# A sequence shared by two cores: cut moved from chunk 8 to chunk 11 of 16, with a program of its own for each core

**Profiler page.** One profiled execution on the slowest core, in us unless ns is written; L12 is line 12 of the kernel. 1 busy time (PEld: TensorE's weight loads), 2 busy tenths in 40 slices (PEclk: granted clock), 3 DMA queues, 4 the chain that ended last, 5 costly groups with the idle time before them and its releaser, 6 DMA issues.

```text
span 3973.6 us, 56381 instructions; the slowest of 8 cores (3896.0 to 3973.6 us)
## 1 busy us (share of the span) xinstructions
PE 2582.9 (65%) x12789; PEld 1501.5 (38%) x12789; DVE 3091.1 (78%) x1963; ACT 2207.8 (56%) x5038; POOL 2964.7 (75%) x1620
## 2 busy tenths in 40 slices
PE   4354554445435376877787877788787866867870
PEld 3243332333323243444444544455453422433430
DVE  1778988889889895979889898898989998542226
ACT  2577676777767764555565655656565553210215
POOL 0889999999999995868778887888888886021003
PEclk7787776677767687989888988899898988988995
DMA  7753646736444265673746637476441422214977
GB/s 155 188 172 127 179 126 178 170 111 179 133 147 141 58 179 98 156 149 82 165 119 142 165 92 182 103 161 162 101 139 51 112 79 84 77 72 169 324 253 254
DMA packets 197729, 569.52 MB, mean 143 GB/s; under 512 B 21624, under 2 KB 87928, under 8 KB 175248
## 3 DMA queue, kind: packets, MB, share of 16 engines
q1 hardware_dynamic: 164736, 433.44, 35.5%
q0 software_dynamic: 32656, 132.36, 17.2%
HBM read 529.25 MB, written 154.14 MB: 172 GB/s over the span
## 4 chain that ended last, share of the span: by engine, by line
DVE 28%; PE 21%; issue 20%; DMA 12%; POOL 9%; ACT 7%; another core or an unknown queue 1%; DVEq 1%; ACTq 0%; SPq 0%; POOLq 0%
DVE PP L1030 13%; DVE hb L1030 10%; POOL hb L575 8%; PE PP L784 7%; PE PP L769 4%; DMA RA<-wbd 3%; DMA RA<-wbx 3%; PE PP L739 3%; DVE hb L1036 2%; PE PP L1265 2%; DMA ys<-r 2%; PE PP L1159 2%; PE PP L1216 1%; ACT PP L899 1%
## 5 line engine op out<-in xcount | busy, mean ns | idle before, releaser
L575 POOL TENSOR_TENSOR hb<-du,bcl 128x1020 f32<-128x1020 f32 x1024 | 2375.1, 2347 | 226.9 <-PE PP L784 225.9
L1030 DVE TENSOR_TENSOR_SCAN hb<-PP,hb 128x1024 f32<-128x1024 f32 x608 | 1374.6, 2282 | 223.9 <-POOL hb L575 132.2
L784 PE MATMUL PP<-hb,sid 128*128 128x512 f32 x2048 | 1017.7, 635 | 188.8 <-ACT PP L932 88.7
L899 ACT ACTIVATE PP<-dring,negA 128x1020 f32<-128x1020 f32 x1024 | 1124.7, 1098 | 2.0 <-issue 1.4
L1030 DVE TENSOR_TENSOR_SCAN PP<-PP,hb 128x1024 f32<-128x1024 f32 x416 | 951.3, 2287 | 120.5 <-ACT hb L920 119.4
L769 PE MATMUL PP<-xib,RA 128*128 128x256 bf16 x4096 | 582.3, 306 | 342.1 <-ACT dring L843 126.3
L769 PEld LDWEIGHTS PP<-xib,RA 128*128 128x128 bf16 x4096 | 435.9, 109 | 533.5 <-issue 445.9
L784 PEld LDWEIGHTS PP<-hb,sid 128*128 128x128 f32 x2048 | 391.3, 206 | 607.7 <-issue 602.5
L739 PE MATMUL PP<-xb,RA 128*128 128x256 bf16 x3072 | 452.8, 311 | 142.6 <-DMA RA<-wbx 57.8
L1036 DVE TENSOR_TENSOR hb<-PP,bcl 128x1024 f32<-128x1024 f32 x416 | 509.6, 1225 | 43.3
L739 PEld LDWEIGHTS PP<-xb,RA 128*128 128x128 bf16 x3072 | 340.4, 112 | 303.0 <-issue 226.0
(11 more groups left out here) (157 smaller groups left out, 1882.7 us busy)
## 6 DMA issues: line engine op xcount, KB each, us to landing
RA<-wbd SPq DMA_DIRECT2D x120, 1024.0 KB, 7.1
RA<-wbx SPq DMA_DIRECT2D x184, 512.0 KB, 4.2
bcl<-bc_hbm SPq DMA_DIRECT2D x128, 256.0 KB, 8.4
wre<-Wre POOLq DMA_DIRECT2D x16, 2048.0 KB, 17.1
RA<-wbc SPq DMA_DIRECT2D x120, 256.0 KB, 3.0
ys<-r SPq DMA_DIRECT2D x48, 512.0 KB
xs<-g SPq DMA_DIRECT2D x26, 768.0 KB, 7.3
bcl<-bc_hbm SPq DMA_DIRECT2D x128, 128.0 KB, 6.7
```

Source lines behind the costliest of these rows:

```text
L575: ge.tensor_tensor(ct3(hb[st % NB][:])[:, :, 1:TA], ct3(du[q % 2][:])[:, :, 1:TA], bcl[n][:, 1:TA].rearrange("p (o t) -> p o t", o=1) .bro ...
L784: mm = te.matmul(YB[:, zb * 512:(zb + 1) * 512], sid128[:], hb[st % NB][:, zb * 512:(zb + 1) * 512], start=False, stop=(n == NST - 1), ski ...
L899: se.activation(out=ct3(dec[b])[:, :, 1:TA], in_=ct3(d_of(q))[:, :, 1:TA], func=AF.Exp, scale=negA[:, n:n + 1]).then_inc(s_dA, 1)
L1030: ve.tensor_tensor_scan(out=hout, data0=dec[b], data1=hb[st % NB][:], initial=0.0, op0=ALU.mult, op1=ALU.add).then_inc(s_scan, 1)
```

**Timings so far.**

| | before |
|---|---|
| median of 3 runs (lowest to highest) | 3996.28 us (3979.71 to 3999.19) |
| the profiled execution's own time | 3975.2 us |
| span of the profiled slowest core (core 1) | 3973.6 us |
| spans of the eight cores | 3959.6, 3973.6, 3946.5, 3967.5, 3899.0, 3921.6, 3927.7, 3896.0 us |
| granted TensorE clock, mean per core | 0.825 to 0.831 |
| busy: VectorE / GpSimd / TensorE / ScalarE | 3091.1 (78%) / 2964.7 (75%) / 2582.9 (65%) / 2207.8 us (56%) |
| busy share of the DMA engines, queues 1 and 0 | 35.5% and 17.2% |

**Task.**

```python
def attn(x, ...):
    xi, res = jnp.split(x @ W_in, 2, axis=-1)
    xi = _silu(causal_depthwise_conv4(xi) + conv_b)
    Bm, Cm = jnp.split(xi @ W_xproj, 2, axis=-1)
    delta = softplus(xi @ W_dt + b_dt)
    # per position i:  h = h * exp(d_i * A) + d_i * B_i * u_i ;  y_i = sum_n(h * C_i)
    _, ys = lax.scan(step, h0, xs)
    y = (ys + xi * D_param) * _silu(res)
    return y @ W_out
def ffn(u, ...):
    s = softmax(u @ centroids.T + expert_biases)   # top 2 of 16
    routed = sum over the chosen e of g_e * (u @ Wr[e].T + br[e])
    shared = (sum_e u @ Ws[e].T + sum(bs)) / 2
    return u + routed + shared
x = _layernorm(x + attn(x)); x = _layernorm(x + ffn(x))
```

**Change tried.** The sequence is cut at chunk 11. A core loads a number and branches on it, on each engine, to one of two complete programs, both generated by the same code from PK (prefix chunks), NK (chunks in all), RB (rows of an expert block) and QT (the quarter at which the conversion of the tail's weights to bf16 begins). The first has no prefix, 11 own chunks and then a tail of 22 tiles; it stops after chunk 10. The second has a prefix of 11 chunks, 5 own ones and a tail of 10 tiles with blocks of 256 rows. With no prefix the residual product of chunk 0 is in the lead-in, and the products of chunk 1 are placed later in chunk 0. In the tail, the shared-expert product of tile t-9 now follows the output projection of tile t. A buffer of the tail holds 14 of up to 22 base tiles: with 22, 8 tiles go to HBM and come back at the end. The rows to be cleared are copied from a block of zeros in HBM.

```diff
+class Cut:
+    def __init__(self, PK, NK, RB, QT):
+        self.PK, self.NK, self.RB, self.QT = PK, NK, RB, QT
+        self.NT = (NK - PK) * TA // 128
+        self.NBLK = (2 * self.NT * 128 - NEXP) // RB + NEXP
+        self.NTHR = self.NT * 128 // RB + 1
+FIRST = Cut(0, KCUT, 384, 9)
+SECOND = Cut(KCUT, KALL, 256, 20)
...
-    bas = [basb[:, t * D:(t + 1) * D] for t in range(NT)]
+    bas = lambda t: basb[:, t % NBAS * D:(t % NBAS + 1) * D]
...
+        for t in range(NT):
+            PRODUCTS += [("o", t), ("s", t - SHLAG)] if t >= SHLAG else [("o", t)]
+        PRODUCTS += [("s", t) for t in range(NT - SHLAG, NT)]
...
 def bc_step(k):
-    return 38 if k + 1 >= PK else 30 + shift(k)
+            if k + 1 >= PK:
+                return 49 if k == 0 else 38
+            return 30 + shift(k)
 def stage_at(k, s):
+            if k < 0 and is_real(0) and s >= 46 and s % 2 == 0 and s < 62:
+                out.append(("rs", 0, (s - 46) // 2))
...
+            if PK == 0:
+                cast_u(0, 0)
+                cast_u(0, 1)
+                for p in range(8):
+                    cast_weights(("rs", 0, p))
...
-                    tail_weights(q - 4 * PK - 1)
+                    tail_weights(q - cut.QT)
...
+            def store_base(t):
+                sy.wait_ge(s_b2, t + 1)
+                if t >= 4:
+                    sy.wait_ge(s_bst[t % 4], 16 * (t // 4))
+                sy.dma_start(out=base_hbm[t * 128:(t + 1) * 128, :], in_=bas(t)).then_inc(s_bst[t % 4], 16)
...
+    first, second = programs(FIRST), programs(SECOND)
+    def on_vector_engine(ve):
+        ve.wait_ge(s_sel, 16)
+        with ve.register("share_dve") as r:
+            ve.reg_load(r, seli[0:1, 0:1])
+            with ve.If_lt(r, 1):
+                first["dve"](ve)
+            with ve.Else():
+                second["dve"](ve)
...
-            xv = np.concatenate([np.zeros((TH, D), np.float32), x[b, 0:TH]], 0)
-            fl = np.zeros((128, 1), np.float32)
+        m["sel"] = np.full((1, 1), j, np.uint32)
```

More of the change, by code:

```diff
@@ L17 @@
 TV = 4096
-TH = 2048
 TA = 256
-NK = TV // TA
-PK = TH // TA
+KALL = TV // TA
+KCUT = 11
 QC = 4
@@ L30 @@
 EPS = 1e-5
-NT = TH // 128
-RB = 384
-NBLK = (2 * TH - NEXP) // RB + NEXP
 NFIX = 16
-NTHR = TH // RB + 1
-NKT = NEXP + NTHR + NBLK
 SW = 20
 NPRE = 8
-NCLR = NBLK + 2 * (NBLK - NFIX)
+NXT = 8
+NBAS = 14
+NU2T = 12
+SHLAG = 9
 NX = 3
@@ L47 @@
 ND = 6
+DEPTH = {"x": NX, "cv": NCV, "dt": NDT}
 POOL_N = (1, 6, 11)
+class Cut:
[6 more added lines that the diff above has]
+SECOND = Cut(KCUT, KALL, 256, 20)
+NTM = max(c.NT for c in (FIRST, SECOND))
+NBM = max(c.NBLK for c in (FIRST, SECOND))
+NKT = max(NEXP + c.NTHR + c.NBLK for c in (FIRST, SECOND))
+XROWS = max(c.NBLK * c.RB for c in (FIRST, SECOND))
+ZROWS = max(c.RB for c in (FIRST, SECOND))
 class Seq:
@@ L110, in weight_of @@
[L110 to L145, removed]
@@ L148 @@
[L148 to L169, removed]
 def build_nc():
@@ L178, in build_nc @@
     xT = dm("xT", [D, TV], F32)
-    flag = dm("flag", [128, 1], F32)
+    sel = dm("sel", [1, 1], I32)
     W_inx = dm("W_inx", [16, 128, 2 * 8 * 128], F32)
@@ L191, in build_nc @@
     bs = dm("bs", [2, D], F32)
-    xN = dm("xN", [TH, D], F32)
+    xN = dm("xN", [TV, D], F32)
     id128f = dm("id128f", [128, 128], F32)
@@ L201, in build_nc @@
     wbd = dm("wbd", [8, 128, 2 * CT * 128], BF16, spk)
-    g_sp = dm("g_sp", [NK, 128, CT * TA], BF16, spk)
-    bc_hbm = dm("bc_hbm", [NK, 32, TA], F32, spk)
-    b0_hbm = dm("b0_hbm", [NK, NST], F32, spk)
+    g_sp = dm("g_sp", [KALL, 128, CT * TA], BF16, spk)
+    bc_hbm = dm("bc_hbm", [KALL, 32, TA], F32, spk)
+    b0_hbm = dm("b0_hbm", [KALL, NST], F32, spk)
     wob = dm("wob", [128, CT * D], BF16, spk)
@@ L208, in build_nc @@
     wsb = dm("wsb", [128, 8 * D], BF16, spk)
-    xs = dm("xs", [NBLK * RB, D], BF16, spk)
-    ys = dm("ys", [NBLK * RB, D], F32, spk)
-    o = dm("o", [TH, D], F32, "ExternalOutput")
+    xs = dm("xs", [XROWS, D], BF16, spk)
+    ys = dm("ys", [XROWS, D], F32, spk)
+    zb16 = dm("zb16", [ZROWS, D], BF16, spk)
+    zb32 = dm("zb32", [ZROWS, D], F32, spk)
+    base_hbm = dm("base_hbm", [(NTM - NBAS) * 128, D], F32, spk)
+    o = dm("o", [NTM * 128, D], F32, "ExternalOutput")
     sb = lambda n, s, t: es.enter_context(nc.sbuf_tensor(n, s, t))
@@ L221, in build_nc @@
     ebt = sb("ebt", [128, NEXP], F32)
+    seli = sb("seli", [1, 1], I32)
     PP = es.enter_context(nc.psum_tensor("PP", [128, 4096], F32))
@@ L259, in build_nc @@
     wslot_e = sid_t[0:3]
-    basb = sb("basb", [128, NT * D], F32)
-    bas = [basb[:, t * D:(t + 1) * D] for t in range(NT)]
-    r1 = sb("r1", [128, 8192], F32)
+    basb = sb("basb", [128, NBAS * D], F32)
+    bas = lambda t: basb[:, t % NBAS * D:(t % NBAS + 1) * D]
+    r1 = sb("r1", [128, NTM * 512], F32)
     u2b = r1[:].bitcast(BF16)
+    yg = [[r1[:, 2048 * i + 1024 * k:2048 * i + 1024 * (k + 1)] for k in range(2)] for i in range(4)]
     xblk = [r1[:, 1536 * i:1536 * (i + 1)].bitcast(BF16) for i in range(2)]
@@ L266, in build_nc @@
     yo = [r1[:, 4608 + 1024 * i:5632 + 1024 * i] for i in range(3)]
-    r2 = sb("r2", [128, 8192], F32)
-    u2T = r2[:].bitcast(BF16)
-    yg = [[r2[:, 2048 * i + 1024 * k:2048 * i + 1024 * (k + 1)] for k in range(2)] for i in range(4)]
+    u2Tb = sb("u2T", [128, NU2T * D], BF16)
+    u2T = lambda t, k: u2Tb[:, t % NU2T * D + k * 128:t % NU2T * D + (k + 1) * 128]
     onef = sb("onef", [128, NEXP], F32)
@@ L275, in build_nc @@
     bsp = [r1[0:2, 4608 + 512 * i:5120 + 512 * i].bitcast(BF16) for i in range(3)]
[L276 to L283, removed]
+    st = sb("st", [128, NTM * SW], F32)
+    oh = [sb(f"oh{k}", [128, NTM * NEXP], F32) for k in range(2)]
+    msk = sb("msk", [128, NTM * NEXP], BF16)
+    gat = sb("gat", [128, NTM * NEXP], BF16)
+    msum = sb("msum", [128, (NTM + 3) // 4 * NEXP], BF16)
+    gT = sb("gT", [NEXP + 6, NTM * 128], BF16)
+    gts = [sb(f"gts{k}", [128, NTM], F32) for k in range(2)]
+    rnk = sb("rnk", [128, NTM * NEXP], F32)
     scs = sb("scs", [128, 64], F32)
@@ L288, in build_nc @@
     mx = sb("mx", [128, 12], F32)
-    ms4 = [sb(f"ms4{g}", [128, NEXP], F32) for g in range(4)]
+    ms4 = [sb(f"ms4{g}", [128, NEXP], F32) for g in range((NTM + 3) // 4)]
     cnt = sb("cnt", [128, NEXP], F32)
@@ L293, in build_nc @@
     sexc = sb("sexc", [128, NEXP], F32)
[L294 to L298, removed]
+    tb1 = RA[:, 0:NBM * NEXP]
+    posf = [sb(f"posf{k}", [128, NTM], F32) for k in range(2)]
+    posi = [sb(f"posi{k}", [128, NTM], I32) for k in range(2)]
+    wif = sb("wif", [128, NBM], F32)
+    widx = sb("widx", [128, NBM], I32)
     nblki = sb("nblki", [1, 1], I32)
@@ L373, in build_nc @@
     s_gt1 = S("s_gt1")
-    s_xt = [S(f"s_xt{i}") for i in range(NT)]
+    s_xt = [S(f"s_xt{i}") for i in range(NXT)]
+    s_sel = S("s_sel")
+    s_zt = S("s_zt")
+    s_bst = [S(f"s_bst{i}") for i in range(4)]
     s_gl = [S(f"s_gl{i}") for i in range(2)]
@@ L388, in build_nc @@
     s_ex = S("s_ex")
-    s_sel = S("s_sel")
+    s_pick = S("s_pick")
     s_msum = S("s_msum")
@@ L416, in build_nc @@
     wbf = {"x": wbx, "cv": wbc, "dt": wbd}
[L417 to L431, removed]
@@ L983, in dve_front @@
-    def dve_front(ve):
-        ve.memset(xr3[:, :, 0:3], 0.0).then_inc(s_halo, 1)
-        ve.wait_ge(s_bits, 1)
-        for i in range(3):
-            ve.memset(ct3(dec[i])[:, :, 0:1], 0.0).then_inc(s_init, 1)
-        ve.memset(carry[:], 0.0).then_inc(s_init, 1)
-        ve.memset(zero4[:], 0.0).then_inc(s_init, 1)
-        ve.memset(g_b[0][:], 0.0).then_inc(s_init, 1)
-        ve.memset(ones[:], 1.0).then_inc(s_idn, 1)
-        ve.wait_ge(s_const, 64)
-        ve.tensor_copy(ident[:], sid128[:]).then_inc(s_idn, 1)
-        def diagonals(p):
-            if p >= NCV:
-                ve.wait_ge(s_mm, USE[("cv", 0, p - NCV)] + 1)
-                ve.wait_ge(s_wst["cv"][p % NCV], 16 * (p // NCV))
-            for i in range(8):
-                ve.tensor_scalar(wcv[p % NCV][:, i * 128:(i + 1) * 128], sid128[:],
-                                 cwt[:, 8 * p + i:8 * p + i + 1], None, ALU.mult).then_inc(s_diag, 1)
-        diagonals(0)
-        diagonals(1)
-        ve.wait_ge(s_expA, 1)
-        ve.tensor_scalar_mul(negA[:], negA[:], -1.0).then_inc(s_negA, 1)
-        for p in range(2, 8):
-            diagonals(p)
-        def combine(q):
-            qd, r = q % 4, q - 4 * PK
-            ve.wait_ge(s_ya, NST * (r + 1))
-            ve.wait_ge(s_sr, r + 1)
-            if r >= 2:
-                ve.wait_ge(s_gst[r % 2], 16 * (r // 2))
-            if r == 0:
-                ve.wait_ge(s_xz, 16 * NCLR)
-            ve.tensor_tensor(g_b[r % 2][:], YB, quarter(sres, qd), ALU.mult).then_inc(s_g, 1)
-        for st in range(NS):
-            k, q, n = st // NSTEP, st // NST, st % NST
-            r = st - NR0
-            b = decay_slot(st)
-            ve.wait_ge(s_dbu, st + 1)
-            ve.wait_ge(s_dA, st + 1)
-            ve.wait_ge(s_pad, st + 1)
```

(248 more changed lines are left out.)

2118 lines of the change are left out of this document (1251 added, 867 removed).

**Predicted.** The slower core of a pair bounds the kernel: lead-in, prefix chunks, own chunks and tail sum to 3541 us on the first and 3593 on the second, which ends last; forecast 3590 us, range 3510 to 3690.

**After the run.** Run time went down by 6.0%.

The changed kernel took 3757.09 us (median of 4 runs, 3739.9 to 3779.09) against 3996.52 us before: ratio 0.9395, 95% interval 0.9326 to 0.9463. That is faster, as was forecast, but 167 us over the 3590 forecast and outside the range. In some executions of any kernel here the cores of one die have a lower granted clock and take some per cent longer; the ratio leaves those out (here the one of 3779.09 us), and the experiments are compared on cores without that.

A forecast was written before the change was run, and what follows sets the result against it.

The forecast's parts named there:

- The direction and its mechanism: Whole kernel: faster by over 0.5% at 97%, as the first core loses eight prefix chunks and takes three more own chunks.
- The second core: Second core of a pair: lead-in 109, eleven prefix chunks 1946 in all, own chunks 1206, tail 441; 3593 us, ending last.
- 35 outside its sum: Second core's own chunks: perhaps 35 us less than the 3593 us sum, because the conversions leave them.
- 35 us off the expert stage: Second core's tail: 476 us less 35 for expert blocks of two tiles, whose weights are as large as before.
- the term of the first core's tail: First core's tail: 614 us plus six tiles at 23, 16 of it up to the experts, gives 752, and 29 for blocks.
- 20 us for conversions of the tail's weights: First core's own chunks: 20 us on top of 2616 for conversions that now fall into full chunks.
- the 270 that the forecast read from VectorE's count: Own chunks of the kernel before: an early one took about 270 us, a later one 235, by VectorE's instructions.
- The lead-in: First core's start before its chunks: grows from 109 us by 15 for the residual product, to 124.
- The expert stage: First core's tail: 16 expert blocks at 14 us each, 217 in all, and 29 for about two blocks beyond 16.
- Gather and norm at 7 us a tile: End of the tail: gather and second norm cost 7 us a tile, 111 us in the kernel before.
- The forecast's way to lose: First core's own chunks all cost 285 us instead of 235, by weight traffic and conversions; about 4040 us, the other side.

**Why the forecast was wrong in its size.**

**The direction and its mechanism were right.** The change moves three of sixteen chunks from the core that computed them after a prefix to its partner, which had computed eight chunks of zeros. With the new code but the cut left at chunk 8, second cores at a granted clock of 0.82 or more ended at 3969 to 3984 us (one at 4034), where those of the kernel before ended at 3896 to 3972, while the first cores were done by 2755 to 2811. With the cut at 11 the pairs end at 3569 to 3738 us. The gain of 6% is that division of work.

**The second core came out as priced, but by cancelling, which is luck.** The forecast of 3593 us stands against 3569 to 3601. On core 7 lead-in, prefix, own chunks and tail were 120 + 1858 + 1136 + 471; the forecast had 109 + 1837 + 1206 + 441. Own chunks were cheaper (1136 us for five, 70 less, where the forecast allowed for 35 outside its sum) because the conversions of the tail's weights to bf16 had gone to the prefix chunks, and those took 1858 / 11 = 169 us, against 167 before. The forecast took 35 us off the expert stage for blocks of two tiles instead of three. That did not come: the stage took 214 us for 16 such blocks, against 218 for 16 blocks of three. TensorE was busy 141 us of it, 195 before, and waited for the blocks' rows, on core 7:

```profile
PE PP L1346 <- DMA r<-xs: 69.4, 7, 12.4
```

In the kernel before that wait was 10.1 us.

**The step that failed is the term of the first core's tail.** The first core ended last, at 3692 to 3738 us, where the forecast had it at 3541 and the second core last. The forecast priced each further tile at 16 us up to the experts, the mean of the kernel before, as if a changed order kept it. The tail up to the first expert product took 480 us instead of 382, half of the 197 us that this core is over. The new order alternates output projection and shared-expert product in two buffers of PSUM, and VectorE's program puts the addition that empties one behind a norm that waits for the product in the other. TensorE waited 132 us for it, with turns of 20.5 and 27.1 us where a turn without that wait takes 12.9. With that addition alone put ahead of the norm the stage of the output projections fell from 359 to 253 us and the kernel from ratio 0.9395 (0.9326 to 0.9463) to 0.9153 (0.908 to 0.9226) of the time before, 3635 us. The tail up to the first expert product was then 367 us, 15 under the forecast's 382: the price of a tile was about right, the order that it assumed was not the one that the changed kernel has. The slower order also cost clock: in the stage TensorE had 0.83 of its full clock and was busy 249 us, and 0.95 and 228 us with the addition moved. At 16 tiles, with the cut at chunk 8, the unmended order cost 28 to 76 us over that of the kernel before. The round trip of 8 tiles through HBM, the natural suspect, is not it: with 8 of 1024 columns transferred the stage took 349 us instead of 352.

**A further miss is where the conversions fall.** The forecast gave the first core 20 us for conversions of the tail's weights "that now fall into full chunks". They fell into full chunks in the kernel before as well (from 1514 to 2812 us of core 1, whose own chunks begin at 1448), so the 1911 us for eight own chunks held them already; without the 20 the own chunks are 52 us over. The first two own chunks of core 1 there took 257 and 254 us, not the 270 that the forecast read from VectorE's count. In the changed kernel the eleven took 248, 237, 242, 248, 273, 264, 244, 235, 231, 232 and 215 us (core 6). The core converts the experts' weights from 1081 to 2052 us and its partner from 1230 to 1856. In the chunk of 273 us, transfers land late (issue, count, KB each, us to landing, median):

```profile
wre<-Wre POOLq DMA_DIRECT2D x4, 2048.0 KB, 23.0
...
bcl<-bc_hbm SPq DMA_DIRECT2D x16, 256.0 KB, 22.3
```

In a chunk without conversions (2144 to 2375 us) the same core has:

```profile
bcl<-bc_hbm SPq DMA_DIRECT2D x16, 256.0 KB, 6.4
```

Single chunks vary (the fifth took 243 to 273 us on first cores running the same program), so chunks 3 to 6, counted from 0, are added up. The four first cores took 1014 to 1032 us for them, and 1021 to 1024 in the run that only moved VectorE's addition, which comes later. With the first core's conversions begun 13 quarters later the two measured cores with a clock of 0.86 or more took 966 and 969, and the chunks with the experts' weights, past the partner's conversions, 239, 232, 234 and 216; such first cores ended at 3628 to 3675 us. With the cut at chunk 8, where the first core converts as in the changed kernel but its partner only after its prefix (from about 1520 us), the three with a clock of 0.85 or more took 977 to 985. Four chunks like the one without conversions would take 924. So of the 100 us above that, some 45 go when the partner's conversions move out of its prefix, and some 60 when the first core's own move later: the one core's conversions make the other's dearer. In the fifth chunk of core 6 with the cut at 8 (partner in its prefix, converting nothing):

```profile
1146.00:1383.00 237.00, 194.86 (x862) 110.49 (x861) 209.83 (x121) 140.42 (x344) 198.72 (x109) 0.91 0.64 171
```
```profile
wre<-Wre POOLq DMA_DIRECT2D x4, 2048.0 KB, 16.3
...
bcl<-bc_hbm SPq DMA_DIRECT2D x17, 256.0 KB, 13.4
```

In the kernel before both cores of a pair converted the experts' weights at the same time too, in own chunks of 234 to 239 us on average. What makes it dear here, the partner's prefix (with chunks of 169 us, where its own ones take 227) or the rows that the first core clears in the same chunks (in the kernel before the clearing was over at 820 us), no run separates. That the two meet in the HBM is argued, not shown. The Trainium skill (HBM Reference, Specifications) says that the two cores of a domain share its bandwidth. The landing times agree with that, but bandwidth alone does not explain it: in the chunk of 273 us the two cores moved 147 and 158 GB/s, and in the expert stage of the kernel before a pair moved 291 and 290.

**Two more terms.** The lead-in took 164 us, not 124: with the residual product, whose 16 weight loads were eight before, it moved 33.3 MB where the kernel before moved 18.2 MB in 109 us, with the DMA engines busy for 88% of it. TensorE waited 55 us for those loads, and 13 us before. The forecast gave 15 us for all of that. The expert stage took 272 us for 18 blocks, not 246: the number of blocks was right (18 on core 6, 17 on the other three first cores), the price of 14 us a block held for the fixed 16 (215 us) and not for the two beyond them, which took 55 us together. Those are run one after the other, and TensorE waits for the rows of each. The first instruction of the two blocks, 31 us apart:

```profile
3530.70 1.01 PE L1346 MATMUL PP<-ident,r 128*128 128x128 bf16 x8 [11.62 <-DMA r<-xs]
...
3561.52 1.01 PE L1346 MATMUL PP<-ident,r 128*128 128x128 bf16 x8 [9.60 <-DMA r<-xs]
```

Gather and norm at 7 us a tile held: 154 us, forecast 153.

**The forecast's way to lose** (285 us for each own chunk of the first core) did not come near: the longest took 273, the mean 243.

**What to carry to other kernels.**

When a change merges two stages through shared banks, do not carry over the mean time per tile: write the order of each engine's program side by side and look for an instruction that frees a buffer behind one that waits for the next product. Free first, then wait; here one moved addition was worth about 100 us (106 in the stage, 0.024 in the ratio). When the two cores of a pair run different programs, look at what the partner transfers at the same time: moving one core's conversions away gave back 45 to 60 us of four chunks here. Price each program on its own clock, DMA load and stage lengths, and check whether a cost is already in the stage that you scale. The moved addition and the later conversions were not run together; with the addition moved, second cores already end at 3589 to 3604 us, so little more can be had without moving the cut again.

**What the runs showed of the hardware.**

The granted clock follows the program and not only the die: first cores had 0.86 and second cores 0.79 beside each other in the same execution. Core 7 had 0.72 over its prefix, where TensorE was busy 858 of 1858 us, and 0.91 over its own chunks, busy 902 of 1136.

The expert stage of a second core took 189 us at 334 GB/s with its partner idle (cut at chunk 8), and 215 us at 294 GB/s in the kernel before, where the partner was in the same stage. Blocks of 256 rows in place of 384 did not shorten it: 214 us for 16 blocks, against 218.
